# A selective-scan decoder block: the skip term seeded by ScalarE, the step projection's eviction moved to ScalarE, and the output bias added to x at the start

**Profiler page.** How to read it: one execution, slowest core, us unless ns; L and a number is a source line. 1 busy time by engine, 2 the same in 40 slices (tenths; PEclk the granted TensorE clock), 3 DMA queues, 4 the chain that set the end, 5 groups by cost and what they waited for, 6 DMA issues and landing times. The chain is left out here.

```text
span 864.2 us, 14211 instructions
## 1 busy us (share of the span) xinstructions
PE 774.3 (90%) x5104; PEld 660.5 (76%) x5104; DVE 642.3 (74%) x740; ACT 570.4 (66%) x1483; POOL 350.5 (41%) x132
## 2 busy tenths in 40 slices
PE   5879799999999999999998569696999999986996
PEld 5869699799798897997995446594988888864553
DVE  4359999999999999999999997511444434466893
ACT  2569979879879779789598773265433323248783
POOL 0018578587587696695784885000000000000000
PEclk9989899999999999999999899998999999998998
DMA  8510201102002002002003500495101100000100
GB/s 287 175 63 1 97 1 37 72 2 86 22 0 86 21 0 86 21 0 98 9 30 129 188 1 21 106 357 137 32 23 41 46 36 37 1 1 1 32 22 32
DMA packets 17692, 52.64 MB, mean 61 GB/s; under 512 B 2434, under 2 KB 3458, under 8 KB 16116
## 3 DMA queue, kind: packets, MB, share of 16 engines
q1 hardware_dynamic: 17652, 52.11, 17.9%
HBM read 48.32 MB, written 3.78 MB: 60 GB/s over the span
## 5 line engine op out<-in xcount | busy, mean ns | idle before, releaser
L998 POOL TENSOR_TENSOR h<-h,bc 128x896 f32<-128x896 f32 x126 | 349.8, 2778 | 191.7 <-DVE h L1371 126.9
L1090 ACT ACTIVATE dA<-dt,a_neg 128x111 f32<-128x111 f32 x1024 | 292.8, 376 | 44.9 <-DVE h L1371 27.7
L1371 DVE TENSOR_TENSOR_SCAN h<-dA,u 128x896 f32<-128x896 f32 x128 | 257.5, 2012 | 7.2 <-ACT dA L1090 7.0
L1208 PE MATMUL yb<-h,ident 128*128 128x224 f32 x1016 | 217.7, 364 | 34.7 <-POOL h L998 33.9
L1208 PEld LDWEIGHTS yb<-h,ident 128*128 128x128 f32 x1016 | 189.8, 194 | 55.3 <-POOL h L998 36.0
L1362 DVE TENSOR_TENSOR u<-dtx,bc 128x896 f32<-128x896 f32 x128 | 142.5, 1114 | 6.9 <-PE pre L1145 2.5
L1152 PE MATMUL pre<-hT,w_in 128*128 (+1 forms) x1024 | 119.8, 277 | 0.9 <-ACT hT L1027 0.6
L1152 PEld LDWEIGHTS pre<-hT,w_in 128*128 128x128 f32 x1024 | 119.5, 194 | 1.3 <-ACT hT L1027 0.8
L1169 PE MATMUL pre<-hid,diag 128*128 128x112 f32 x512 | 59.3, 275 | 0.0
L1169 PEld LDWEIGHTS pre<-hid,diag 128*128 128x128 f32 x512 | 59.2, 192 | 0.0
L1220 PE MATMUL pre<-w_out,ym 128*112 128x512 f32 x128 | 58.3, 598 | 0.0
(11 more groups left out here) (167 smaller groups left out, 914.9 us busy)
## 6 DMA issues: line engine op xcount, KB each, us to landing
bc<-bc_dram SPq DMA_DIRECT2D x8, 1792.0 KB, 6.5
raw<-in_L_ffn_w_dram SPq DMA_DIRECT2D x2, 4096.0 KB, 30.3
w_in<-in_L_attn_W_in_dram SPq DMA_DIRECT2D x8, 512.0 KB, 8.1
hT<-in_ctx_dram SPq DMA_DIRECT2D x4, 750.0 KB
kv<-in_ctx_dram SPq DMA_DIRECT2D x4, 750.0 KB
w_out<-in_L_attn_W_out_dram SPq DMA_DIRECT2D x1, 2048.0 KB
x<-in_x_dram SPq DMA_DIRECT2D x8, 224.0 KB, 2.5
x_dram<-x SPq DMA_DIRECT2D x8, 224.0 KB, 2.3
```

The source lines that it names most:

```text
L998: i = nc.gpsimd.tensor_tensor(states, states, of_states(bc[p], 1, k), ALU.mult)
L1090: i = nc.scalar.activation(dA[:, k % RA, (c * NU + n) * L + 1:(c * NU + n + 1) * L], dt[p][:, ct, 1:L], ACT.Exp, scale=a_neg[:, ct, state: ...
L1208: i = nc.tensor.matmul(yb[g % 2][:, 0:NC * L].rearrange("p (c t) -> p c t", c=NC), ident[:, :], h[:, k % RH, :, n, :], start=(q == 0 and n ...
L1371: nc.vector.tensor_tensor_scan(states, dA[:, k % RA, :], u[:, k % RU, 0:NC * NU * L], 0.0, ALU.mult, ALU.add).then_inc(scan_done, 1)
```

**Starting point.**

- Median of 3 runs: 864.27 us (863.55 to 868.27)
- Profiled execution, its own time: 866.07 us
- Span of its profile: 864.2 us
- Granted PE clock, mean: 0.97
- PE busy: 774.3 us (90%)
- DVE busy: 642.3 us (74%)
- ACT busy: 570.4 us (66%)
- POOL busy: 350.5 us (41%)

**Task.**

```python
# x: (8, 112, 512)   ctx: (8, 375, 512)   d_inner 1024, 16 states, 4 taps, dt rank 128
def attn(hidden_states, ...):                       # called with layernorm(x)
    proj = hidden_states @ W_in + b_in
    hidden, gate = jnp.split(proj, 2, axis=-1)
    conv_out = silu(causal_depthwise_conv(hidden, conv_w, conv_b))
    xproj = conv_out @ W_x
    dt_in, Bm, Cm = jnp.split(xproj, [128, 144], axis=-1)
    delta = softplus(dt_in @ W_dt + b_dt)            # the step
    A = -jnp.exp(a_log)
    # h = exp(delta * A) * h + (delta * x) * B ;  y = sum over states of h * C
    y = selective_scan(conv_out, delta, Bm, Cm, A)
    y = y + conv_out * d_param                       # the skip term
    y = y * silu(gate)
    return y @ W_out + b_out

x = x + attn(layernorm(x))
x = x + cross_attention(layernorm(x), ctx)
x = x + bitlinear_ffn(layernorm(x))
```

**Patch.**

- ACT writes conv times d_param into the accumulator bank before the sums of each group; PE's sums then all add to it (`start=False`). The two DVE operations per group that added the term are gone. PE waits for ACT's seed at each group's first unit. One matmul per bank opens the accumulation once, at the start.
- The eviction of the step projection with its bias (`keep_z`) goes from DVE (two operations of 448 columns per entry) to ACT (eight of 112 columns); ACT's Abs and Exp for the softplus move from slot 13 to slot 12.
- POOL adds b_out, loaded as a broadcast, to all rows of x at the start. The result is stored to a scratch tensor in DRAM, from which the residual's input is loaded per entry. The bias matmul before each output projection is gone. DVE normalises a row only after POOL has read it.

```diff
-    kh=2, raw=5, silu=8, kx=10, el=13, ln=15,
+    kh=2, raw=5, silu=8, kx=10, el=12, ln=15,
...
+    xb_dram = nc.dram_tensor("xb_dram", [B, L, DM], F32).ap()
...
+            bout = y[0][0:L, :, :].rearrange("p c t -> p (c t)")[:, 0:DM]
+            moved = bc[1][0:L, :, :, :].rearrange("p a n t -> p (a n t)")[:, 0:(B - 1) * DM].rearrange("p (b d) -> p b d", b=B - 1)
...
                 @block.sync
                     sp.dma_start(rows[:, 0, :], x[0]).then_inc(x_in, 16)
+                    sp.dma_start(bout, b_out.partition_broadcast(L)).then_inc(bout_loaded, 16)
...
-                        if this:
+                        if this and not (isinstance(b, int) and b == 0):
                             due(sp, x1_stored, left)
-                            sp.dma_start(x1[:, :], x[b]).then_inc(xr_in, 16)
+                            sp.dma_start(x1[:, :], xb_dram[b]).then_inc(xr_in, 16)
 
                     spread(0, 0)
+                    sp.wait_ge(moved_ready, B)
+                    sp.dma_start(xb_dram[1:B].rearrange("b t d -> t b d"), moved).then_inc(moved_stored, 16)
+                    sp.wait_ge(moved_stored, 16)
                     run(sp, period)
...
                 @block.gpsimd
+                    def moved_inputs(b):
+
+                        dst = x1[:, :] if b == 0 else moved[:, b - 1, :]
+                        nc.gpsimd.tensor_tensor(dst, rows[:, b, :], bout, ALU.add).then_inc(moved_ready, 1)
...
+                    pool.wait_ge(bout_loaded, 16)
+                    pool.wait_ge(x_in, 16)
+                    moved_inputs(0)
+                    pool.wait_ge(rest_in, 16)
+                    for b in range(1, B):
+                        moved_inputs(b)
                     run(pool, period)
...
                 @block.scalar
+                    def keep_z(b):
+
+                        act.wait_ge(conv_ready, b + 1)
+                        for half in range(2):
+                            act.wait_ge(z_psum, 2 * b + half + 1)
+                            for c in range(4):
+                                ct = 4 * half + c
+                                i = nc.scalar.activation(z[:, ct, :], (pre0, pre1)[half][:, c * L:(c + 1) * L],
+                                                         ACT.Identity, bias=vec[:, ct, BDT:BDT + 1])
+                            i.then_inc(z_ready, 1)
...
+                    def skip_term(b, p, g):
+
+                        due(act, y_ready, GROUPS * b + g - 1)
+                        for c in range(NC):
+                            ct = NC * g + c
+                            i = nc.scalar.activation(yb[g % 2][:, c * L:(c + 1) * L], conv[p][:, ct, :], ACT.Identity,
+                                                     scale=vec[:, ct, DP:DP + 1])
+                        i.then_inc(skip_ready, 1)
...
                     def period(b, p, late, this, more):
                         for s in range(UNITS):
+                            unit = unit_at(b, p, s, SUM_LAG, late, this)
+                            if unit and unit[2] % UPC == 0:
+                                skip_term(unit[0], unit[1], unit[2] // UPC)
                             unit = unit_at(b, p, s, DECAY_LAG, late, this)
                             if unit:
                                 decays(*unit)
...
+                                if s == at["z"]:
+                                    keep_z(b + 1)
                                 if s == at["el"]:
                                     exp_of(b + 1, 1 - p)
...
                     keep_xp(0)
+                    keep_z(0)
                     rstd_of(1, B - 1, 2)
                     exp_of(0, 0)
...
+                    act.wait_ge(sums_open, 1)
                     run(act, period)
 
                 @block.tensor
                     def sum_states(b, p, k):
                         g, q = k // UPC, k % UPC
                         if q == 0:
-                            due(pe, y_ready, GROUPS * b + g - 1)
+                            pe.wait_ge(skip_ready, GROUPS * b + g + 1)
...
-                                                 h[:, k % RH, :, n, :], start=(q == 0 and n == 0),
+                                                 h[:, k % RH, :, n, :], start=False, skip_group_check=True,
...
                     def project_out(b, p, half):
                         if half == 0:
                             pe.wait_ge(x1_ready, b + 1)
-                            nc.tensor.matmul(pre0[0:L, :], ones_row[:, :], bout[:, :], start=True, stop=False)
...
-                                                 start=False, stop=(c == CT - 1))
+                                                 start=(c == 0), stop=(c == CT - 1))
...
+                    for i in range(2):
+                        m = nc.tensor.matmul(yb[i][:, 0:NC * L], ident[:, :], w_in[:, 0, 0:NC * L], start=True, stop=True)
+                    m.then_inc(sums_open, 1)
...
                 @block.vector
                         for b in range(first, first + n):
+                            dve.wait_ge(moved_ready, b + 1)
                             nc.vector.tensor_scalar(rows[:, b, :], rows[:, b, :], mv[:, b, 0:1], rstd[:, b:b + 1],
                                                     ALU.subtract, ALU.mult).then_inc(hn_ready, 1)
-
-                    def keep_z(b):
-
-                        for half in range(2):
-                            dve.wait_ge(z_psum, 2 * b + half + 1)
-                            bias = vec[:, 4 * half:4 * half + 4, BDT:BDT + 1].broadcast_to([P, 4, L])
-                            nc.vector.tensor_tensor(z[:, 4 * half:4 * half + 4, :], quad((pre0, pre1)[half], None),
-                                                    bias, ALU.add).then_inc(z_ready, 1)
...
                     def gated(b, p, g):
 
                         dve.wait_ge(nsum_done, UNITS * b + UPC * (g + 1))
-                        for c in range(NC):
-                            ct = NC * g + c
-                            nc.vector.scalar_tensor_tensor(out=yb[g % 2][:, c * L:(c + 1) * L], in0=conv[p][:, ct, :],
-                                                           scalar=vec[:, ct, DP:DP + 1], in1=yb[g % 2][:, c * L:(c + 1) * L],
-                                                           op0=ALU.mult, op1=ALU.add).then_inc(y1_done, 1)
-                        dve.wait_ge(y1_done, CT * b + NC * (g + 1))
...
                     def residual(b):
                         dve.wait_ge(out_psum, 2 * b + 4)
-                        dve.wait_ge(xr_in, 16 * b + 16)
+                        dve.wait_ge(moved_ready, 1)
+                        due(dve, xr_in, 16 * b)
```

More of the change, by code:

```diff
@@ L814, in decoder_block @@
             hid_bias = sb("hid_bias", [P, CT, 1])
-            bout = sb("bout", [1, DM])
-            ones_row = sb("ones_row", [1, L])
             stats = sb("stats", [L, B, 6])
@@ L848, in decoder_block @@
             cleared = sem("cleared")
+            sums_open = sem("sums_open")
+            bout_loaded, moved_ready, moved_stored = sem("bout_loaded"), sem("moved_ready"), sem("moved_stored")
             stats_seen = sem("stats_seen")
@@ L865, in decoder_block @@
             taken_done, taken_ready = sem("taken_done"), sem("taken_ready")
-            prod_done, y1_done, y_ready, out_psum, x1_ready = (
-                sem("prod_done"), sem("y1_done"), sem("y_ready"), sem("out_psum"), sem("x1_ready"))
+            prod_done, skip_ready, y_ready, out_psum, x1_ready = (
+                sem("prod_done"), sem("skip_ready"), sem("y_ready"), sem("out_psum"), sem("x1_ready"))
             GROUPS = CT // NC
@@ L933, in _ @@
                     sp.dma_start(w_out[:, :, :], W_out.rearrange("(c p) n -> p c n", p=P)).then_inc(w_out_loaded, 16)
-                    sp.dma_start(bout[:, :], b_out.unsqueeze(0)).then_inc(w_out_loaded, 16)
                     def value(v):
@@ L1048, in silus @@
                         act.wait_ge(mix_ready, 2 * b + 2)
-                        due(act, y1_done, CT * (b - 1))
+                        due(act, skip_ready, GROUPS * (b - 1))
                         nc.scalar.activation(conv[p][:, :, :], z[:, :, :], ACT.Silu).then_inc(conv_ready, 1)
@@ L1115, in period @@
                                     ln_of(b + 1, 1 - p)
-                    act.wait_ge(cleared, 3)
+                    act.wait_ge(cleared, 2)
                     rstd_of(0, 1, 1)
@@ L1265, in _ @@
                     pe.sem_inc(out_psum, 2)
-                    pe.wait_ge(cleared, 3)
+                    pe.wait_ge(cleared, 2)
                     pe.wait_ge(ident_ready, 2)
@@ L1291, in _ @@
                         turn_h(b)
+                    for i in range(2):
+                        m = nc.tensor.matmul(yb[i][:, 0:NC * L], ident[:, :], w_in[:, 0, 0:NC * L], start=True, stop=True)
+                    m.then_inc(sums_open, 1)
                     pe.wait_ge(hT_ready, B)
-                    pe.wait_ge(w_out_loaded, 32)
+                    pe.wait_ge(w_out_loaded, 16)
```

(6 more changed lines are left out.)

**After the run.** Run time went down by 1.1%.

The changed kernel took 856.47 us, median of 4 runs (855.78 to 856.70), against 864.62 us (863.55 to 868.27) for the kernel before on the same chip: a ratio of 0.989, 95% interval 0.985 to 0.992.

A forecast was written before the change was run, and what follows sets the result against it. The prediction took VectorE to set the scan loop, with TensorE close behind and capping the gain; 864 - 10 (seven entries) - 3 (last entry) + 3 (start) = 854, plus 1 us for ScalarE: 855 us, range 845 to 868.

The forecast's parts named there:

- The cap: In the scan loop, VectorE loses 5.2 us per entry, but TensorE can give only about 2.0 while projections run; 1.4 taken.
- The idle 0.9 us: TensorE's idle time per entry in the scan loop, counted with the bias matmuls' 1.1 us as what TensorE can give.
- ScalarE's wait for the convolution: In the scan loop, ScalarE's 3.4 us wait per entry for the convolution should shrink as ScalarE runs later.
- the forecast's own rival: In the loop, ScalarE keeps its 3.4 us waits, reaches 60 us or more; entry 1 us longer, about 872 us; slower: 0.16.
- ScalarE's added work: In the loop, 16 small operations per entry cost ScalarE about 4.3 us: 51.1 becomes 55.4 of 59.
- The start: Before the first scan, ScalarE evicts the step projection ahead of the second rstd, so everything behind comes some 3 us later.
- First and last entry: Seven entries gain 1.4 us each; the last gains 3 us, as no projection loads TensorE and VectorE alone decides.
- The loop's term: In the scan loop, 1.4 us gained in each of seven entries, 10 us in all.
- the 1 us given back: Added to the summed time of 854 us for ScalarE's share, making 855 us.

**Why the prediction was right in its size, and where its steps missed.**

**The main cause.** Before the change two ways through the loop were equally long, one over VectorE's work and one over TensorE's, at 60.6 us per batch entry. The change shortens both, VectorE's by the skip term and the step eviction, TensorE's by the bias matmul, and only that makes an entry 1.16 us shorter. With the ScalarE parts alone an entry took 60.64 us and the kernel 864.6 us, 0.996 of the kernel before on the same chip; with the bias part alone 60.68 us and 865.5 us, 1.000 of it; with both 59.50 us and 856.5 us, 0.989 of it.

The trace of the kernel before shows the tie in one place. In order of time:

```profile
238.46 1.78 PE L1208 MATMUL yb<-h,ident 128*128 128x224 f32 x8 [0.90 <-POOL h L998]
...
272.07 0.62 DVE L1324 TENSOR_TENSOR z<-pre,vec 128x448 f32<-128x448 f32 x1 [0.27 <-PE pre L1194]
...
281.08 3.60 PE L1220 MATMUL pre<-w_out,ym 128*112 128x512 f32 x8
...
283.84 0.57 DVE L1388 SCALAR_TENSOR_TENSOR yb<-conv,vec,yb 128x112 f32<-128x112 f32 x2
...
284.75 0.68 DVE L1403 TENSOR_TENSOR x<-pre,x 112x512 f32<-112x512 f32 x1
```

Both ways run over TensorE from 238.46 us to the step projection, and over VectorE from the residual at 284.75 to the step inputs. They part only in between: VectorE works without a gap from the step eviction to the residual, and TensorE ends the output projection at 284.68 by the model, 0.07 us ahead of it. So the relief that counts on VectorE is what lies in between, the step eviction and one of the four pairs of skip-term operations. With the step eviction put back on VectorE and the rest of the change kept, an entry took 60.07 us: 0.6 us shorter than before, as much as that one pair takes.

**The cap.** The prediction said that VectorE would be relieved by 5.2 us per entry but that TensorE could give only 2.0, its idle 0.9 us and the bias matmul's 1.1, and took 1.4 of them. Measured were 1.17 us per entry in mid-loop. The cap was right in kind: putting the 1.1 us matmul back cost 1.14 us per entry. The idle 0.9 us was not there to be taken: it is one wait per entry for GpSimd, behind VectorE's step inputs, and it rose from 0.9 to 1.2 us (0.90 at 238.46 us before, 1.16 at 238.94 in the changed kernel).

**ScalarE's wait for the convolution.** The prediction said that this wait, 3.4 us per entry, would shrink as ScalarE ran later. That step failed: it stayed at 3.5 us, and ScalarE became part of the way that holds the loop. It went the way of the forecast's own rival, in which ScalarE keeps that wait and comes to 60 us or more per entry; the entry became shorter and not longer, since ScalarE had 5.2 us of other waits per entry (2.4 for scans, 2.7 for the step) that the added work could fill, and in the changed kernel they are gone. In the changed kernel ScalarE works without a gap over 0.7 us from the convolution's second eviction to the third group's seed. In order of time:

```profile
249.40 1.09 ACT L1061 ACTIVATE z<-pre,vec 128x112 f32<-128x112 f32 x4 [3.50 <-PE pre L1214]
250.36 6.78 ACT L1128 ACTIVATE dA<-dt,a_neg 128x111 f32<-128x111 f32 x24
257.16 1.28 ACT L1068 ACT_TABLE_LOAD   x1
258.45 0.95 ACT L1068 ACTIVATE conv<-z 128x896 f32<-128x896 f32 x1
...
261.08 1.09 ACT L1074 ACTIVATE gate<-pre,vec 128x112 f32<-128x112 f32 x4 [0.70 <-PE pre L1197]
...
273.21 1.98 ACT L1092 ACTIVATE z<-pre,vec 128x112 f32<-128x112 f32 x8
275.22 0.96 ACT L1098 ACTIVATE hid<-z 128x896 f32<-128x896 f32 x1
275.38 3.60 PE L1264 MATMUL pre<-w_out,ym 128*112 128x512 f32 x8
...
278.05 0.62 ACT L1116 ACTIVATE yb<-conv,vec 128x112 f32<-128x112 f32 x2
278.82 1.75 PE L1253 MATMUL yb<-h,ident 128*128 128x224 f32 x8
280.41 3.60 PE L1264 MATMUL pre<-w_out,ym 128*112 128x512 f32 x8
...
283.84 3.19 PE L1253 MATMUL yb<-h,ident 128*128 128x224 f32 x16
284.05 0.69 DVE L1437 TENSOR_TENSOR x<-pre,x 112x512 f32<-112x512 f32 x1 [1.34 <-PE pre L1264]
...
296.31 2.08 POOL L1010 TENSOR_TENSOR h<-h,bc 128x896 f32<-128x896 f32 x1 [2.23 <-DVE dtx L1389]
```

Read as one way: ScalarE from 249.40 to the end of the seed at 278.67 us (29.3 us); TensorE's sum and the output projection's second half to the residual at 284.05 (5.4); VectorE to the end of the step inputs at 296.16 (12.1); GpSimd's product to 298.39 (2.2); then TensorE's sum and the matmuls of the convolution, up to where ScalarE takes the convolution of the next entry at 308.9 (10.5), one entry after 249.4. The five pieces fill an entry of 59.5 us. Three runs show that the seed is on it. Leaving 0.9 us of TensorE's output projection out behind the seed gave 58.64 us per entry; leaving the same out ahead of it gave 59.53, and TensorE waited for the seed instead. With that second kernel's seed written one slot earlier the entry was 58.62 us.

TensorE's own work ties with that way to a few hundredths of a us. The sum starts 3.44 us after the first of the eight matmuls ahead of it (275.38 to 278.82), just as it does behind the second half (3.43), where no seed is waited for; with 0.9 us left out ahead of the seed it took 3.42 us where it takes 2.58 with the seed early, so TensorE waited 0.84 us. That is why the bias matmul, which also lies ahead of the seed, costs its full length of 1.1 us. The Trainium skill warns of TensorE's busy time in "Perfetto Trace Analysis", section Identifying the Most-Contended Engine: pipelined matmuls look smaller in a trace, which makes it a poor measure of how close the engine is to its roofline. No run here measures that distance. What they show is that 58.8 us busy of 60 did not say which of TensorE's work counted: 0.9 us of it ahead of the seed could go without a gain, and the same behind it gave 0.86.

**ScalarE's added work.** Sixteen operations were costed at 4.3 us per entry. They show as 13.1 + 9.9 us in 300 us, or 4.6 us per entry, close. ScalarE's busy time rose from 51.1 to 55.6 us in 60, where 55.4 was said.

**The start.** Some 3 us later was said, since the second rstd now stands behind the step eviction and two table loads. It came 3.2 us later, and with the first eviction alone back on VectorE 3.0 us came back and the kernel took 853.5 us. A table load takes 1.28 us in these traces. The Trainium skill, "ScalarE: Activation LUTs", section What ACT_TABLE_LOAD costs, names about 1283 ns for it, and the trace agrees. The same section adds a drain of about 1380 ns to each switch; here none shows: in the lines above the decays end at 257.14 us, the load starts at 257.16, and the next operation starts at 258.45, right behind it.

**First and last entry.** Seven entries were to gain 1.4 us each. The first gained only 0.4: in it VectorE waits 2.0 and 3.5 us for ScalarE's first decays in both kernels, and a later wait for decays grew from 1.6 to 3.3 us. The last entry and what drains after it gained 3.9 us, where 3 were said. The reason given, that VectorE alone decides there, was wrong: in the kernel before VectorE waits 4.9 us for TensorE's output projection in that entry, and the stretch of 73.80 us became 71.04 with the ScalarE parts alone, 71.71 with the bias part alone and 69.86 with both.

```profile
527.32 0.69 DVE L1403 TENSOR_TENSOR x<-pre,x 112x512 f32<-112x512 f32 x1 [4.92 <-PE pre L1220]
```

**The sum.** Said were -10 - 3 + 3, and 1 given back: 855 us. Measured were -7.4 - 3.9 + 3.2 = -8.1 in the scan part: 856.5 us. The loop's term was too large by 2.6 us and the last entry's too small by 0.9. That the total came within 1.5 us owes something to luck: these two errors and the 1 us given back offset each other in part.

**What to carry to other kernels.**

When an engine that is always busy is relieved, look at once for a second way of the same length. If the next engine shows 59 us of 60, the relief of either alone may be worth nothing, and both together only go down to a third way. Find where the two ways part and where they meet again: only the work in between counts.

The third way can run over the engine that took the work. Then its sum of busy time does not decide, but the stretch without a gap between one thing that it waits for and one thing that others wait for. An operation that others wait for goes as early in that stretch as its inputs allow.

An operation moved in a loop is also moved in the start-up code, where nothing may cover it: leave it where it was there.

**What the runs showed of the hardware that was not expected.**

A wait of TensorE reads shorter in the trace than it is, since the matmuls before it count as busy up to their modelled ends. In the changed kernel the eight matmuls of 275.38 us count as busy until 278.98, though the next ones start at 278.82. With 0.9 us less work ahead of the seed the trace showed a wait of 0.69 us; from start to start it was 0.84 us (3.42 us where 2.58 is the unhindered length), and the loop agrees with the 0.84: 0.9 us of work was left out and the entry gained nothing. With two more small operations on ScalarE behind each seed the wait read 0.40 us and was 0.55 (3.99 for 3.44), and an entry grew by 0.58. The starts of two groups of matmuls tell such a wait better than the idle time between them.
